# Ones through TensorE before x lands, block sums inside the fifth projection, the second batch transposed before the context, and four neighbouring tokens to a partition

## The chip, the cores and the metric

The kernel runs on one core of a Trainium2 chip (trn2). The metric is the device time of one execution in microseconds; what is compared is the median over runs. The profile is that of one execution.

## What is computed

A gated cross-attention block and a gated mixture of experts, for 2 batches of 512 tokens with 256 features, in float32:

```python
x = x + tanh(g_xattn) * attention(layernorm(x), ctx, ctx, mask, Wq, Wk, Wv, Wo, bo)  # 16 heads of 64
x = x + tanh(g_ffn) * ffn(layernorm(x), Wg, bg, W1, b1, W2, b2)                      # 8 experts

# attention: where mask is True the score becomes the most negative number, then softmax
# over 1024 context rows, so only keys beyond a batch's valid length are seen
# ffn: idx = argmax(softmax(x @ Wg + bg)); out = gelu(x @ W1[idx] + b1[idx]) @ W2[idx] + b2[idx]
```

The mask is the same for all query rows of a batch. A batch whose rows leave some keys unmasked needs only the 32-key blocks that hold those keys.

## The kernel before

The program is written engine by engine, with semaphores between them, so each engine's order is the order of its own code. x, the masks and the normed rows lie with 128 tokens on the partitions and a tile index beside them: tile q of batch b holds tokens 128 q to 128 q + 127, row p of it on partition p. A column `TOKEN` beside each row of x holds the token's number; the expert stage sorts whole rows (features, mean, variance, number) into chunks by expert with indirect DMAs, and writes results back to the row that the number names.

**Prologue.** SP's queue loads, in this order, x of batch 0 (L401), the query weights (L409), the mask of batch 0 (L405), x and mask of batch 1, the key and the value weights (L414, L415). GpSimd meanwhile writes constants: zeros for the identity, `eps`, `ones` (the second count of `ident_ready`), the identity, and more. VectorE (from L1052) takes statistics and the norm of batch 0's four tiles; TensorE transposes them (`xn_transposes(0)`, L1500) into two PSUM banks, of which ScalarE (L721) and VectorE (L1056) copy one each into `xnT`.

**Queries of batch 0.** TensorE then makes eight projections (`project_q(0, m)`, L1567), each of two calls of 128 rows by 512 columns, into PSUM banks 0 to 3 in turn. ScalarE copies the even ones out (L728), VectorE the odd ones (L992, `take_q`); from the fifth on, a projection waits for the copy of the one that used its bank, four before it. On ScalarE, the square root for batch 1's variance and the tanh of the gates stand between its copies of projections 0 and 2.

**The window.** VectorE reduces both masks to blocks of 32 keys (`any_visible`, L1000 to L1007); TensorE sums what the partitions found with one product against ones (`visit_sums`, L1507), placed with the b1 transposes (L1845) behind the third projection; VectorE turns the sums into the first visible block of each batch (`find_windows`, L1014 to L1027), releases `visit_ready`, and goes on to copy b1, to the statistics and the norm of batch 1 and to its remaining copies. SP waits for `visit_ready` and loads 160 context rows of each batch (L434, L435).

**Keys, values, attention.** If one window of 160 keys is enough for each batch (it is, here), every engine takes the branch `rest(False)`. TensorE transposes batch 0's context (`window_context(0)`, L1590 and L1591), then batch 1's normed rows (`xn_transposes(1)`), then projects keys (L1674), values (L1656, L1661), and works through scores (L1607), transposes of probabilities (L1623, L1630) and products with values (L1641, L1648). ScalarE copies the transposed context (L759), then batch 1's transposes (L883, L885). Batch 1's queries are projected in the last steps of batch 0's attention. The output projection (L1526), the routing and the experts (L1855, L1866, L1877) follow.

Of the kernel before, what the change touches and what calls it, by code (L numbers as in the profile page):

```python
# [26 lines left out]
I32 = mybir.dt.int32  # L27
U8 = mybir.dt.uint8
U16 = mybir.dt.uint16
P = 128  # L30
# [66 lines left out]
def flamingo_kernel(nc, x, ctx_in, mask, g_xattn, g_ffn, wq, wk, wv, wo, bo, wg, bg, w1, b1, w2, b2, out):  # L97
    B, N, D = x.shape
# [4 lines left out]
    E, _, I = w1.shape  # L103
# [5 lines left out]
    QT = N // P  # L109
    TT = B * QT  # L110
# [17 lines left out]
    RW = D + 4  # L128
    MEAN, VAR, RSTD, TOKEN = D, D + 1, D + 2, D + 3
# [6 lines left out]
    with ExitStack() as stack:  # L136
        def sb(name, shape, dt=F32):
            return stack.enter_context(nc.sbuf_tensor(name, shape, dt))

        def sem(name):  # L140
            return stack.enter_context(nc.semaphore(name))
# [14 lines left out]
        rows = sb("rows", [P, TT, RW])  # L156
# [4 lines left out]
        ones = sb("ones", [P, P])  # L161
# [95 lines left out]
        bank = [pair[:, i] for pair in (s_bank[0], s_bank[1], t_bank, o_bank) for i in range(2)]  # L257

        s_x = [sem(f"s_x{b}") for b in range(B)]
        s_wq = sem("s_wq")  # L260
        s_mask = [sem(f"s_mask{b}") for b in range(B)]
# [3 lines left out]
        ident_ready = sem("ident_ready")  # L265
# [133 lines left out]
        def _(sp):  # L399
            def load_x(b):  # L400
                sp.dma_start(x_sb[:, b * QT:(b + 1) * QT, :],  # L401
                             x[b].rearrange("(q p) d -> p q d", p=P)).then_inc(s_x[b], 16)

            def load_mask(b):
                sp.dma_start(mask_sb[:, b * QT:(b + 1) * QT, :],  # L405
                             mask[b].rearrange("(q p) k -> p q k", p=P)).then_inc(s_mask[b], 16)

            load_x(0)
            sp.dma_start(wq_sb[:], wq.rearrange("(c p) n -> p c n", p=P)).then_inc(s_wq, 16)  # L409
# [114 lines left out]
        def _(pool):  # L524
# [3 lines left out]
            for e in range(E):  # L528
# [2 lines left out]
            nc.gpsimd.affine_select(out=ident[:], in_=ident[:], compare_op=ALU.not_equal, fill=1.0, base=0,  # L531
                                    pattern=[[-1, P]], channel_multiplier=1).then_inc(ident_ready, 1)

            nc.gpsimd.iota(rows[:, :, TOKEN:RW].rearrange("p t o -> p (t o)").bitcast(I32), pattern=[[P, TT]], base=0,
                           channel_multiplier=1)
            nc.gpsimd.iota(tile_start[:], pattern=[[P, STEPS]], base=2 * P, channel_multiplier=0,
                           allow_small_or_imprecise_dtypes=True)
            nc.gpsimd.iota(chunk_row[:], pattern=[[CH * P, E]], base=0, channel_multiplier=0,
# [15 lines left out]
                                    pattern=[[1, P]], channel_multiplier=-1).then_inc(route_const, 1)  # L554
# [407 lines left out]
        def _(dve):  # L962
# [3 lines left out]
            def then(ins):  # L966

                steps[0] += 1
                ins.then_inc(dve_step, 1)
                dve.wait_ge(dve_step, steps[0])  # L970
# [18 lines left out]
            def take_q(b, m):  # L989

                dve.wait_ge(q_ps, b * M + m + 1)
                nc.vector.tensor_copy(q_sb[:, b, m, :], bank[m % 4]).then_inc(q_dve, 1)  # L992

            def any_visible(b):

                tiles_b = slice(b * QT, (b + 1) * QT)
                dve.wait_ge(s_mask[b], 16)
                for t in range(b * QT, (b + 1) * QT, 2):
                    pairs = mask_sb[:, t:t + 2, :].rearrange("p t k -> p (t k)").bitcast(U16)
                    last = nc.vector.tensor_reduce(rowmin[:, t:t + 2, :].rearrange("p t c -> p (t c)"),  # L1000
                                                   pairs.rearrange("p (n k) -> p n k", k=KB // 2), AX.X, ALU.min)
                then(last)
                then(nc.vector.tensor_scalar(rowmin[:, tiles_b], rowmin[:, tiles_b], 257.0, None, ALU.is_ge))
                nc.vector.tensor_reduce(blockmin[:, b], rowmin[:, tiles_b].rearrange("p q c -> p c q"), AX.X, ALU.min)
                then(nc.vector.tensor_reduce(fullrow[:, tiles_b], rowmin[:, tiles_b], AX.X, ALU.min))
                then(nc.vector.tensor_reduce(fullb[:, b:b + 1], fullrow[:, tiles_b], AX.X, ALU.max))
                nc.vector.tensor_tensor(visit_p[:, b], fullb[:, b:b + 1].broadcast_to([P, NB]), blockmin[:, b],  # L1007
                                        ALU.subtract).then_inc(visit_part, 1)

            def find_windows():  # L1010

                dve.wait_ge(route_const, 1)
                dve.wait_ge(visit_ps, 1)
                then(nc.vector.tensor_scalar(block_seen[:].rearrange("o b c -> o (b c)"), bank[6][0:1, 0:B * NB], -P + 0.5,  # L1014
                                             None, ALU.is_gt))
                nc.vector.tensor_tensor(block_first[:], block_seen[:], block_left[:].unsqueeze(1).broadcast_to([1, B, NB]),
                                        ALU.mult)
                then(nc.vector.tensor_tensor(block_last[:], block_seen[:],
                                             block_no[:].unsqueeze(1).broadcast_to([1, B, NB]), ALU.mult))
                nc.vector.tensor_reduce(window_first[:], block_first[:], AX.X, ALU.min)  # L1020
                then(nc.vector.tensor_reduce(window_last[:], block_last[:], AX.X, ALU.max))
                then(nc.vector.tensor_scalar(window_first[:], window_first[:], float(NB), float(NB - WB), ALU.add, ALU.min))
                nc.vector.tensor_copy(window[:], window_first[:])
                then(nc.vector.tensor_tensor(window_last[:], window_last[:], window_first[:], ALU.subtract))
                then(nc.vector.tensor_reduce(window_over[:], window_last[:], AX.X, ALU.max))
                nc.vector.tensor_scalar(one_each[:, 0:1], window_over[:], WB - 0.5, None, ALU.is_lt)
                nc.vector.tensor_scalar(one_each[:, 1:2], window_over[:], WB - 0.5, None, ALU.is_gt)\  # L1027
                    .then_inc(visit_ready, 1)
                dve.wait_ge(visit_ready, 1)
# [27 lines left out]
            any_visible(0)  # L1057
            any_visible(1)
            take_q(0, 1)
            find_windows()  # L1060
            dve.wait_ge(b1_ps, 1)
            nc.vector.tensor_copy(b1T[:].rearrange("p c e -> p (c e)"), bank[7][:, 0:IC * E]).then_inc(b1_ready, 1)
            dve.wait_ge(s_x[1], 16)
            variance(range(QT, TT))
            take_q(0, 3)
            norm(QT, TT, xn, ln_ready)
            for m in range(5, M, 2):
                take_q(0, m)
# [421 lines left out]
        def _(pe):  # L1490

            pe.sem_inc(later.ctxT_ps, 1)
            pe.wait_ge(ident_ready, E + 3)

            def xn_transposes(b):

                for i in range(QT):
                    pe.wait_ge(ln_ready, b * QT + i + 1)
                    for c in range(DC):
                        last = nc.tensor.transpose(bank[4 + c][:, i * P:(i + 1) * P],  # L1500
                                                   xn[:, b * QT + i, c * P:(c + 1) * P], ident[:])
                        if i == QT - 1:
                            last.then_inc(pro_ps, 1)

            def visit_sums():
                pe.wait_ge(visit_part, B)
                nc.tensor.matmul(bank[6][0:1, 0:B * NB], ones[:, 0:1], visit_p[:].rearrange("p b c -> p (b c)"),  # L1507
                                 start=True, stop=True).then_inc(visit_ps, 1)

            xn_transposes(0)  # L1510
            pe.wait_ge(s_wq, 16)
            pe.wait_ge(pro_act, 1)
            done = pe.alloc_register("pe_done")
# [43 lines left out]
            def project_q(b, m):  # L1557
                if m >= 4:
                    pe.wait_ge(q_dve if m % 2 else q_act, b * KU + m // 2 - 1)
                elif b > 0:  # L1560

                    pe.wait_ge(first.negm_ready, 4 * (b * PER - 1 + m // 2))
                for c in range(DC):
                    if b == 0 and m == 0 and c == 1:

                        pe.wait_ge(pro_dve, 1)
                    last = nc.tensor.matmul(bank[m % 4], wq_sb[:, c, m * P:(m + 1) * P],  # L1567
                                            xnT[:, c, b * N:(b + 1) * N], start=(c == 0), stop=(c == DC - 1))
                last.then_inc(q_ps, 1)
# [268 lines left out]

            for m in range(M):
                project_q(0, m)  # L1840
                if m == 2:
                    visit_sums()
                    pe.wait_ge(s_b1, 16)
                    for ic in range(IC):
                        last = nc.tensor.transpose(bank[7][:, ic * E:(ic + 1) * E], b1_rows[:, ic * P:(ic + 1) * P],  # L1845
                                                   ident[0:E, 0:E])
                    last.then_inc(b1_ps, 1)
# [79 lines left out]

            def rest(later_too):

                if later_too:  # L1930
                    context(first, 0, 0)
                else:
                    window_context(0)
                xn_transposes(1)
                for b in range(B):
                    if b > 0:
                        before_projection(0, later_too)
# [66 lines left out]
                with pe.If(pe.value_load(over_any[0:1, 0:1], min_val=0, max_val=1) > 0):  # L2004
# [3 lines left out]
                    for k in range(NV):  # L2008
                        with pe.If(used > k):
# [5 lines left out]
                            for c in range(DC):  # L2015
                                last = nc.tensor.matmul(bank[4][:, 0:I], sxT[:, k % 2, c * P:(c + 1) * P],
                                                        w1_sb[:, bass.ds(e, 1), c, :].rearrange("p e i -> p (e i)"),
                                                        start=(c == 0), stop=(c == DC - 1))
# [43 lines left out]
```

## Time and profile before

| what | us |
|---|---|
| median of 3 runs | 228.03 (227.6 to 228.96) |
| the profiled execution | 228.34 |
| its span, first to last instruction | 226.6 |
| TensorE busy with products | 195.6 (86%) |
| VectorE, ScalarE, GpSimd busy | 124.1, 103.9, 89.3 |

A busy time is a sum over stages with different limits; TensorE's is of pipelined products with modelled ends. The page cuts the span into 40 slices of 5.67 us. The chain of waits is followed back from the last instruction, so it shows at each moment what the end depended on. A float32 product shows as two instructions in the trace, a transpose as one.

### The profile page before, as it was taken

The page shows a single profiled execution, that of the slowest core. Times are in us where ns is not written, and L with a number is a line of the kernel's source. Part 1 is how long each engine was busy: PE and PEld are TensorE (multiplying, and loading weights), DVE is VectorE, ACT ScalarE, POOL GpSimd, SP SyncE. Part 2 cuts the span into 40 slices and gives each one's busy share as a digit, 9 for nine tenths or more (in the row PEclk, how much of TensorE's full clock was granted, in tenths as well). Part 3 has the DMA queues.
Part 4 walks back from the last instruction along what each step waited for, and adds up shares of the span by engine and source line. Part 5 has one row for each costly group of instructions (what it writes and reads, how often), then busy time and mean ns, then how long its engine had stood idle before and what let it go on. Part 6 is the DMA issues. An engine that isn't in the chain of part 4 may idle for free.

```text
span 226.6 us, 3916 instructions
## 1 busy us (share of the span) xinstructions
PE 195.6 (86%) x1236; PEld 140.6 (62%) x1236; DVE 124.1 (55%) x525; ACT 103.9 (46%) x372; POOL 89.3 (39%) x129
## 2 busy tenths in 40 slices
PE   0399899889999999999998899999999994289950
PEld 0244376547676544888956566758899992269940
DVE  0698623788997421342279899898243540044520
ACT  2110532799998114002267989976313441124410
POOL 6000450457667900000007995778100077322460
PEclk9999999999999999999999999999999998559995
DMA  3992385999997000820000115000000025400011
GB/s 104 360 389 99 104 327 167 338 303 317 279 253 232 1 0 3 277 93 0 0 4 5 65 31 185 4 0 0 4 0 0 0 73 153 121 32 13 32 49 21
DMA packets 21185, 25.16 MB, mean 111 GB/s; under 512 B 1875, under 2 KB 19741, under 8 KB 21024
## 3 DMA queue, kind: packets, MB, share of 16 engines
q1 hardware_dynamic: 19136, 22.51, 32.1%
q0 software_dynamic: 1152, 2.12, 2.8%
q8 instruction: 13, 0.21, 0.4%
q10 hardware_dynamic: 864, 0.15, 0.4%
q14 instruction: 20, 0.16, 0.2%
HBM read 14.14 MB, written 11.68 MB: 114 GB/s over the span
## 4 chain that ended last, share of the span: by engine, by line
PE 63%; ACT 15%; DVE 10%; another core or an unknown queue 3%; issue 3%; DMA 2%; POOL 1%; POOLq 0%; DVEq 0%; ACTq 0%
ACT probs L768 13%; PE o_bank L1526 12%; PE s_bank L1567 11%; PE s_bank L1866 7%; PE o_bank L1877 6%; PE o_bank L1648 4%; PE s_bank L1674 4%; DVE probs L1225 3%; PE s_bank L1607 3%; PE t_bank L1623 3%; DMA rows<-in_x_dram 2%; PE o_bank L1641 2%; PE s_bank L1855 2%; PE t_bank L1656 2%
## 5 line engine op out<-in xcount | busy, mean ns | idle before, releaser
L608 POOL TENSOR_TENSOR probs<-probs,r_col 128x512 f32<-128x512 f32 x32 | 33.3, 1042 | 66.4 <-DVE r_col L1236 65.2
L768 ACT ACTIVATE probs<-probs,negm_run 128x160 f32<-128x160 f32 x128 | 53.0, 415 | 6.9 <-DVE negm_run L1225 6.9
L1225 DVE CUSTOM_DVE_ANT_0 probs<-s_bank,maskneg 128x160 f32<-128x160 f32 x128 | 32.6, 321 | 2.3 <-PE s_bank L1607 2.3
L1567 PE MATMUL s_bank<-xnT,wq_sb 128*128 128x512 f32 x64 | 31.6, 646 | 1.3 <-ACT q_sb L728 0.7
L1526 PE MATMUL o_bank<-wo_sb,oT 128*128 128x256 f32 x128 | 28.6, 379 | 0.0
L1526 PEld LDWEIGHTS o_bank<-wo_sb,oT 128*128 128x128 f32 x128 | 23.9, 190 | 3.5 <-issue 0.5
L1877 PE MATMUL o_bank<-oT,k_sb 128*128 128x256 f32 x64 | 17.6, 401 | 7.6 <-ACT k_sb L869 6.1
L768 ACT ACTIVATION_READ_ACCUMULATOR probs<-probs,negm_run 128x1 f32 x128 | 23.9, 187 | 0.0
L1567 PEld LDWEIGHTS s_bank<-xnT,wq_sb 128*128 128x128 f32 x64 | 12.8, 207 | 17.1 <-issue 15.5
L587 POOL DMA_INDIRECT out_dram<-oT x16 | 15.8, 989 | 18.9 <-DVE oT L1174 16.7
L1607 PE MATMUL s_bank<-k_sb,q_sb 64*128 64x160 f32 x256 | 22.0, 311 | 0.0
L1174 DVE SCALAR_TENSOR_TENSOR oT<-o_bank,gate,oT 128x256 f32<-128x256 f32 x16 | 7.6, 483 | 24.9 <-PE o_bank L1877 13.7
L1607 PEld LDWEIGHTS s_bank<-k_sb,q_sb 64*128 64x128 f32 x256 | 17.9, 186 | 4.6 <-issue 4.0
L1623 PE MATMUL t_bank<-ident,probs 128*128 128x128 f32 x128 | 17.9, 280 | 1.8 <-issue 1.1
L1866 PE MATMUL s_bank<-k_sb,q_sb 128*128 128x128 f32 x128 | 18.8, 294 | 0.0
L1623 PEld LDWEIGHTS t_bank<-ident,probs 128*128 128x128 f32 x128 | 13.7, 141 | 7.8 <-issue 6.3
L869 ACT ACTIVATE k_sb<-s_bank,b1T 128x128 f32<-128x128 f32 x32 | 10.0, 364 | 18.0 <-PE s_bank L1866 10.4
L1866 PEld LDWEIGHTS s_bank<-k_sb,q_sb 128*128 128x128 f32 x128 | 17.3, 208 | 0.9 <-ACT k_sb L860 0.4
L572 POOL DMA_INDIRECT sorted_rows<-rows,place x8 | 8.0, 1005 | 24.0 <-DVE place L1118 22.3
L1648 PE MATMUL o_bank<-pT,v_sb 128*64 128x256 f32 x128 | 17.5, 393 | 0.0
L1877 PEld LDWEIGHTS o_bank<-oT,k_sb 128*128 128x128 f32 x64 | 11.4, 199 | 9.4 <-ACT k_sb L869 6.7
L992 DVE COPY q_sb<-s_bank 128x512 f32<-128x512 f32 x8 | 5.5, 686 | 14.5 <-PE s_bank L1567 14.5
(148 smaller groups left out, 282.0 us busy)
## 6 DMA issues: line engine op xcount, KB each, us to landing
sorted_rows<-empty_row SPq DMA_DIRECT2D x8, 1040.0 KB, 13.6
oT<-in_L_ffn_W_dram SPq DMA_DIRECT2D x1, 2048.0 KB, 18.7
q_sb<-in_L_ffn_W_dram SPq DMA_DIRECT2D x1, 2048.0 KB, 8.3
oT<-sorted_rows SPq DMA_DIRECT2D x1, 1040.0 KB, 5.8
oT<-sorted_rows SPq DMA_DIRECT2D x8, 130.0 KB, 2.1
rows<-in_x_dram SPq DMA_DIRECT2D x2, 512.0 KB, 7.7
wq_sb<-in_L_xattn_Wq_dram SPq DMA_DIRECT2D x1, 1024.0 KB, 8.3
mask_sb<-in_mask_BxSxS_bk_dram SPq DMA_DIRECT2D x2, 512.0 KB, 9.9
```

What stands on the lines that cost most here:

```text
L587: nc.gpsimd.indirect_dma_start(out=out_rows, in_=srow[g][:, p, 0:D], in_offset=None, out_offset=bass.IndirectOffsetOnAxis(ap=srow[g][:, p, ...
L608: nc.gpsimd.tensor_tensor(window_wide(u), window_wide(u), r.rearrange("p i h -> p (i h)") .unsqueeze(2).broadcast_to([P, 4, WIDE]), ALU.mult)
L768: last = nc.scalar.activation(window_part(u, i, h), window_part(u, i, h), ACT.Exp, bias=negm_run[at], scale=-1.0, accum_out=l_run[at])
L869: last = nc.scalar.activation(hT[:, p % 2, at], hT_bank(p)[:, at], ACT.Gelu, bias=bias(ic))
L1225: nc.vector.tensor_tensor_reduce(window_part(u, i, h), s_bank[u % 2][:, h, i * CK:i * CK + WK], maskneg[:, q, 0:WK], -SCALE, LARGEST, ALU. ...
L1526: last = nc.tensor.matmul(bank[6 + tt % 2][:, 0:D], oT[:, b, m, q * P:(q + 1) * P], wo_sb[:, m, :], start=(m == 0), stop=(m == M - 1))
L1567: last = nc.tensor.matmul(bank[m % 4], wq_sb[:, c, m * P:(m + 1) * P], xnT[:, c, b * N:(b + 1) * N], start=(c == 0), stop=(c == DC - 1))
L1607: last = nc.tensor.matmul(s_bank[u % 2][:, h, i * CK:i * CK + WK], q_sb[head_rows[h], b, m, q * P:(q + 1) * P], k_sb[head_rows[h], m, 0:WK ...
L1623: last = nc.tensor.transpose(bank[4 + a][:, h * HALF + i * P:h * HALF + (i + 1) * P], window_wide(u)[:, 2 * i + h, :], ident[:])
L1648: last = nc.tensor.matmul(o_bank[head_rows[h], a, 0:HALF], v_sb[:, 0, at * DH:(at + 1) * DH], wide_pT[:, a, h, :], start=False, stop=True)
L1866: last = nc.tensor.matmul(hT_bank(e)[:, ic * P:(ic + 1) * P], w1_sb[:, e, c, ic * P:(ic + 1) * P], sxT[:, e % 2, c * P:(c + 1) * P], start ...
L1877: last = nc.tensor.matmul(bank[6 + p % 2][:, 0:D], hT[:, p % 2, ic * P:(ic + 1) * P], weights(ic), start=(ic == 0), stop=(ic == IC - 1))
```

## The change

The loads of x and of the masks give each partition four neighbouring tokens instead of four that lie 128 apart, and the token numbers follow. TensorE makes 16 products of `ones` with `ones` as soon as `ones` is written, and two more behind the first batch's transposes; their results are overwritten. The block sums move from behind the third projection to between the two calls of the fifth, the b1 transposes from behind the third to behind the fifth. VectorE copies the fourth projection ahead of the window search instead of behind the second batch's statistics. In `rest`, the second batch's normed rows are transposed ahead of the context and not behind it; ScalarE's order of copies stays.

```diff
--- before.py
+++ after.py
@@ -399,11 +399,11 @@
         def _(sp):
             def load_x(b):
                 sp.dma_start(x_sb[:, b * QT:(b + 1) * QT, :],
-                             x[b].rearrange("(q p) d -> p q d", p=P)).then_inc(s_x[b], 16)
+                             x[b].rearrange("(p q) d -> p q d", q=QT)).then_inc(s_x[b], 16)
 
             def load_mask(b):
                 sp.dma_start(mask_sb[:, b * QT:(b + 1) * QT, :],
-                             mask[b].rearrange("(q p) k -> p q k", p=P)).then_inc(s_mask[b], 16)
+                             mask[b].rearrange("(p q) k -> p q k", q=QT)).then_inc(s_mask[b], 16)
 
             load_x(0)
             sp.dma_start(wq_sb[:], wq.rearrange("(c p) n -> p c n", p=P)).then_inc(s_wq, 16)
@@ -531,8 +531,8 @@
             nc.gpsimd.affine_select(out=ident[:], in_=ident[:], compare_op=ALU.not_equal, fill=1.0, base=0,
                                     pattern=[[-1, P]], channel_multiplier=1).then_inc(ident_ready, 1)
 
-            nc.gpsimd.iota(rows[:, :, TOKEN:RW].rearrange("p t o -> p (t o)").bitcast(I32), pattern=[[P, TT]], base=0,
-                           channel_multiplier=1)
+            nc.gpsimd.iota(rows[:, :, TOKEN:RW].rearrange("p t o -> p (t o)").bitcast(I32), pattern=[[N, B], [1, QT]],
+                           base=0, channel_multiplier=QT)
             nc.gpsimd.iota(tile_start[:], pattern=[[P, STEPS]], base=2 * P, channel_multiplier=0,
                            allow_small_or_imprecise_dtypes=True)
             nc.gpsimd.iota(chunk_row[:], pattern=[[CH * P, E]], base=0, channel_multiplier=0,
@@ -1057,12 +1057,12 @@
             any_visible(0)
             any_visible(1)
             take_q(0, 1)
+            take_q(0, 3)
             find_windows()
             dve.wait_ge(b1_ps, 1)
             nc.vector.tensor_copy(b1T[:].rearrange("p c e -> p (c e)"), bank[7][:, 0:IC * E]).then_inc(b1_ready, 1)
             dve.wait_ge(s_x[1], 16)
             variance(range(QT, TT))
-            take_q(0, 3)
             norm(QT, TT, xn, ln_ready)
             for m in range(5, M, 2):
                 take_q(0, m)
@@ -1490,6 +1490,15 @@
         def _(pe):
 
             pe.sem_inc(later.ctxT_ps, 1)
+
+            def keep_busy(count):
+
+                for _ in range(count):
+                    nc.tensor.matmul(bank[0][:, 0:P], ones[:], ones[:], start=True, stop=True)
+
+
+            pe.wait_ge(ident_ready, 2)
+            keep_busy(16)
             pe.wait_ge(ident_ready, E + 3)
 
             def xn_transposes(b):
@@ -1508,6 +1517,7 @@
                                  start=True, stop=True).then_inc(visit_ps, 1)
 
             xn_transposes(0)
+            keep_busy(2)
             pe.wait_ge(s_wq, 16)
             pe.wait_ge(pro_act, 1)
             done = pe.alloc_register("pe_done")
@@ -1561,6 +1571,8 @@
 
                     pe.wait_ge(first.negm_ready, 4 * (b * PER - 1 + m // 2))
                 for c in range(DC):
+                    if b == 0 and m == 4 and c == 1:
+                        visit_sums()
                     if b == 0 and m == 0 and c == 1:
 
                         pe.wait_ge(pro_dve, 1)
@@ -1838,8 +1850,7 @@
 
             for m in range(M):
                 project_q(0, m)
-                if m == 2:
-                    visit_sums()
+                if m == 4:
                     pe.wait_ge(s_b1, 16)
                     for ic in range(IC):
                         last = nc.tensor.transpose(bank[7][:, ic * E:(ic + 1) * E], b1_rows[:, ic * P:(ic + 1) * P],
@@ -1927,11 +1938,11 @@
 
             def rest(later_too):
 
+                xn_transposes(1)
                 if later_too:
                     context(first, 0, 0)
                 else:
                     window_context(0)
-                xn_transposes(1)
                 for b in range(B):
                     if b > 0:
                         before_projection(0, later_too)
```

## Rows read from the trace of the kernel before

**Rows 1.** The page's second part: TensorE's granted clock in 40 slices, tenths.
```profile
PEclk9999999999999999999999999999999998559995
```

**Rows 2.** Timeline of weight loads: start, us, engine, line, operation, count, idle before.
```profile
16.62 0.34 PEld L1567 LDWEIGHTS s_bank<-xnT,wq_sb 128*128 128x128 f32 x1 [0.52 <-issue]
17.24 0.19 PEld L1567 LDWEIGHTS s_bank<-xnT,wq_sb 128*128 128x128 f32 x1 [0.28 <-issue]
17.67 0.19 PEld L1567 LDWEIGHTS s_bank<-xnT,wq_sb 128*128 128x128 f32 x1 [0.24 <-issue]
```

**Rows 3.** Timeline of TensorE's products, first 30 us.
```profile
8.79 1.94 PE L1500 MATMUL t_bank<-ident,pT 128*128 128x128 f32 x8 [8.79 <-DVE pT L986]
11.37 8.18 PE L1567 MATMUL s_bank<-xnT,wq_sb 128*128 128x512 f32 x12 [0.64 <-ACT xnT L721]
...
25.99 3.70 PE L1567 MATMUL s_bank<-xnT,wq_sb 128*128 128x512 f32 x8 [0.68 <-ACT q_sb L728]
```

**Rows 4.** The chain that ended last, first 45 us: start, us, what.
```profile
0.79 5.02 DMA rows<-in_x_dram
...
10.55 0.59 ACT xnT L721
11.14 0.23 issue
...
21.89 1.32 DVE stats L974 x4
...
23.97 1.28 ACT L837
...
25.99 3.70 PE s_bank L1567 x8
...
30.41 1.02 PE t_bank L1500 x8
31.43 4.35 PE s_bank L1674 x32
```

**Rows 5.** Timeline of VectorE, first 20 us.
```profile
8.23 1.38 DVE L986 TENSOR_SCALAR pT<-rows 128x256 f32<-128x256 f32 x4
...
11.37 2.33 DVE L1000 TENSOR_REDUCE rowmin<-mask_sb 128x64 f32<-128x1024 uint16 x2
...
18.44 0.68 DVE L992 COPY q_sb<-s_bank 128x512 f32<-128x512 f32 x1
19.86 0.21 DVE L1014 TENSOR_SCALAR block_seen<-o_bank 1x64 f32<-1x64 f32 x1 [0.74 <-PE o_bank L1507]
```

**Rows 6.** Timeline of TensorE's products in the expert stage, 183 to 208 us.
```profile
183.34 1.06 PE L1866 MATMUL s_bank<-k_sb,q_sb 128*128 128x128 f32 x8
...
196.85 2.08 PE L1877 MATMUL o_bank<-oT,k_sb 128*128 128x256 f32 x4 [6.06 <-ACT k_sb L869]
...
201.04 2.07 PE L1866 MATMUL s_bank<-k_sb,q_sb 128*128 128x128 f32 x8
```

**Rows 7.** Busy time by microsecond there; the third column from the end is the granted clock.
```profile
190.00:191.00 1.00, 0.79 (x4) 0.36 (x2) 0.48 (x1) 0.00 (x0) 0.69 (x2) 1.00 0.23 78
191.00:192.00 1.00, 0.00 (x0) 0.00 (x0) 0.00 (x0) 0.00 (x0) 0.73 (x1) 0.53 0.86 230
...
204.00:205.00 1.00, 1.00 (x7) 1.00 (x7) 0.00 (x0) 0.04 (x1) 0.00 (x0) 0.64 0.00 0
```

**Rows 8.** Timeline of GpSimd, first microseconds.
```profile
0.95 0.20 POOL L527 MEMSET ones<- 128x128 f32 x1
```

**Rows 9.** Half-microseconds (last column GB/s), and the first mask's load, issued at 1.85.
```profile
3.00:3.50 0.50, 0.00 (x0) 0.00 (x0) 0.00 (x0) 0.00 (x0) 0.50 (x3) 1.00 0.67 156
15.00:15.50 0.50, 0.50 (x2) 0.25 (x1) 0.50 (x1) 0.34 (x1) 0.00 (x0) 1.00 1.01 401
...
DMA to landing us min/median/max: 9.4/9.4/9.4
```

**Rows 10.** Busy time of L1623's transposes alone in the attention; granted clock third last.
```profile
48.80:50.90 2.10, 1.15 (x8) 1.00 1.08 314
```

## The prediction

> **What bounds the kernel now.** I read the page's slices first, then the chain that ended last over the first 45 us, then VectorE's, TensorE's and the weight loads' timelines of that stretch, because nearly all of the change lies before the keys are projected. After that point the kernel works on the same tiles in the same order, so a shift of that point shifts the end.
>
> The slices say 9 or more for TensorE's clock everywhere but near slices 34 to 36 and at the end [rows 1]. At the start this is misleading: in the first projections the weight loads come 0.85 us apart and last 0.34 us up to 16.62, and from the next on, at 17.24, they come 0.43 us apart and last 0.19 [rows 2]. So the products themselves show TensorE at its lower level (1.2 GHz) until about 17.0 and at the upper one (2.4 GHz) from there. Dense products had begun at 11.37 [rows 3]: 5.6 us at half speed, with little but eight transposes before.
>
> The chain: x lands 5.02 us after its issue, its norm and transposes follow, ScalarE copies them at 10.55, and TensorE projects from 11.37. Then the chain leaves TensorE: the window search on VectorE, the statistics of the second batch at 21.89, ScalarE's table load at 23.97 (1.28 us), its copy of the third projection, and only then the seventh projection at 25.99 [rows 4]. The seventh needs the bank of the third; that copy stands on ScalarE behind the square root of the second batch's variance and the tanh. TensorE was idle 0.68 us for it already [rows 3]. VectorE is the longer road: from 11.37 it reduces two masks until 18.5 and waits 0.74 us for the block sums before it searches the windows [rows 5]. The projections have almost no slack to give away: a faster TensorE mainly arrives early at the seventh.
>
> The third thing to see is what an idle stretch does to the clock. TensorE worked last at 190.79 (196.85 less 6.06) [rows 6]; the granted clock is 1.00 in the microsecond from 190, 0.53 in the next, and 0.64 from 204 on its way up [rows 7], that is, it fell at about 191.1 and rose at about 204.7. After dense products resumed at 201.04 it stayed at the lower level for 3.7 us more.
>
> **The change part by part**, against the profiled execution (228.34, span 226.6; the median of the runs is 228.03, 0.3 lower, so I add the sum to the median).
>
> (a) *Products of ones ahead.* The ones exist at 1.15 [rows 8]. Sixteen float products are 32 instructions, as a projection's two calls show as four. Eight such instructions take 2.07 us at the lower level and 1.06 at the upper [rows 6], so 32 take 8.3 or 4.2 us, and end between 7.2 and 8.2 if the clock rises after 3.7 or 5.6 us of them, the two durations above. The first transposes are wanted at 8.79 less the gain of (b), 7.6. Both prices hold a last product's tail, which 32 in a row pay once, so I cost them at nothing, hidden by the wait for x; without that cover, with the clock rising only at their end, they delay the transposes by 1.9 us (9.5 less 7.6). The two further products after the transposes fit in the 0.64 us wait for ScalarE's copy [rows 3].
>
> What it buys: the norm ends at 9.61 [rows 5], its transposes at 10.73 at the lower level [rows 3]. At the upper one eight take 1.02 instead of 1.94 us [rows 3, 4] and follow the norm's own pace, so they end at about 10.15: 0.55 earlier. TensorE gains all of that and afterwards 2.8 us more on the projections. VectorE gains less: its mask reduction also needs the first mask, which lands at 1.85 + 9.4 = 11.25 [rows 9], against a start at 11.37 [rows 5]. Bounds 0.1 (the mask lands no earlier) and 0.55; I take 0.3, since the mask's pieces grow as well. On the chain: -0.3.
>
> (b) *Partitions hold four neighbouring tokens.* Bytes are the same, the pieces of x and mask grow from 1 KB to 4 KB, so SP issues the same seven loads with fewer pieces in two of its shapes; x, the first query weight, the mask and all behind them keep their order. No row shows x in this form. In x's stretch DMA moved 156 GB/s; 401 GB/s is what weights with 4 KB rows reach [rows 9]. At those rates 512 KB take 3.3 or 1.3 us, so the landing comes 0 to 2.0 us earlier. I take 1.2, a bit over the middle: the form is that of the faster row, the place (the first transfer, with ScalarE's small ones beside it) that of the slower. On the chain: -1.2. The weights and the mask follow on the same queue and move along. Reordering tokens leaves each expert's count per batch as it was; the scatters, the gathers and the output rows keep number and size. I cost them at nothing; if order in memory mattered it would show in the wait of 6.06 us for sorted rows [rows 6], in either direction.
>
> (c) *Block sums in the fifth projection, the fourth's copy ahead of the window search.* The copy took 0.68 for the second projection, and takes the place of the 0.74 us wait [rows 5]: -0.1 (0 to -0.1). It no longer fills the wait for the square root, but nobody waits for VectorE there. With TensorE fast, 4.5 projections of 1.75 us (3.70 for two with their tail [rows 4]) bring the sums to 18.6 - 1.2 = 17.4, when the mask reductions end (18.5 - 1.2 - 0.3 = 17.0) and before that copy does, so the sums cost VectorE nothing. The b1 transposes move one and a half projections back; VectorE asks for them after 2 us of search.
>
> (d) *Second batch ahead of the context.* Before, the copy of the transposed context ran behind 1.02 us of the second batch's transposes, and the keys' projection began at 31.43, 5.44 after the seventh projection [rows 4]. Now nothing stands between. A copy of 512 columns took 0.59 and its reader came 0.23 later [rows 4]; this one has 320 columns. I take +0.75 (0.6 to 0.85). The context itself is no cover: SP asks for it right after the search, and the seventh projection waits for a longer chain from that same search.
>
> (e) *Where TensorE's lead goes.* Projections start at 11.37 - 1.2 - 0.55 = 9.6. Six at 1.75, and 0.5 for sums and b1, end at 20.6. The seventh is released at 25.99 - 1.2 - 0.3 - 0.1 = 24.4. TensorE stands idle for some 3.8 us, where it idled 0.68. The clock fell 0.3 us into the idle time after 190.79 [rows 6, 7], so I expect it to fall here, and the seventh and eighth projections, the transposes and the first key projections to run at the lower level. Dense work at that level lasted 5.6 us at the start and 3.7 us after 201.04; half of it is lost: 2.8 or 1.85. I take 2.8, the row with the same projections. On the chain: +2.8.
>
> Against this stands a rule of the Trainium skill, "TensorE: Matmul & The Clock Gate", section "Why this matters for your kernels": warm up with matmuls first, and leave no long idle gaps between bursts. Its first half is what the change follows, its second what the change breaks; by the first half alone the sum would lack (e).
>
> Sum: -0.3 - 1.2 - 0.1 + 0.75 + 2.8 = +1.95; 228.03 + 1.95 = 230.0.
>
> **The rivals.**
>
> *The clock survives the wait* (not slower). The place is the idle stretch before the seventh projection. For it: TensorE kept its upper level over the 0.68 us. Against: 3.8 us is far more than the 0.3 after 190.79. Then (e) is nothing and the sum is -0.85: 227.2. It decides from the point where TensorE's idle time is short enough, for instance if the search takes less of VectorE than I think.
>
> *x lands as early as its bytes allow and the clock recovers soon.* (b) at -2.0 and (e) at 1.85: -0.3 - 2.0 - 0.1 + 0.75 + 1.85 = +0.2: 228.2, no change. For it: the pieces have the form of the 401 GB/s row. Against: the load is the first one, beside small ones.
>
> *The ones do not carry over to the projections*, so the change does not do what it says. Between the ones and the first projection there are about 2 us of waiting and transposes. If the clock falls in them, the projections begin at 11.37 - 1.2 = 10.2 at half speed, and the sums, now one and a half projections later, come after 4.5 of 1.75 us and the 2.8 us lost: at 20.9, the search at 21.2 instead of 19.86. The seventh projection moves by +1.3, TensorE still idles over 3 us before it, and with (d) and (e) the sum is 1.3 + 0.75 + 2.8 = +4.85: 232.9. Against: from 48.8 to 50.9, with 1.15 of 2.10 us in transposes, the clock stayed at 1.00 [rows 10]. The Trainium skill, same page, section "Part 4: PE-mode transpose", says that transposes do not count as busy time for the gate; by that rule this rival would be the likely one, and [rows 10] speaks against it without excluding it.
>
> **How the numbers follow.** Forecast 0.50 (230.0; its own range 229.0 to 231.2 from the bounds of (b) and (e)); clock survives 0.18; early landing and short fall 0.17; ones lost 0.08; the rest, anything behind the keys, 0.07 to both sides. The range 227.2 to 231.8 takes in the forecast, both better cases at their middles and an x that lands no earlier (+1.2), and leaves out the ones lost and half of the tails of the rest. A measurement of this kernel can tell about 0.5%, 1.14 us, from no change. Faster by more: the clock survives with x at 1.6 or better, 0.12 with part of the rest: 0.15. Within: the rest of that rival, nearly all of the third case, a little of the forecast: 0.29. Slower: 0.56.
>
> **What would show it.** (a) transposes of the first batch about 0.13 apart and no weight load of 0.34 in the first six projections; (b) VectorE's first statistics at 4.6 rather than 5.83; (c) no idle time before the search; (d) a wait of TensorE for the context's copy; (e) idle time of 3 to 4 us before the seventh projection, released by ScalarE's copy, and weight loads of 0.34 behind it. The prediction is wrong if the seventh projection starts less than 2 us after the sixth ends, if it runs at the upper level, or if x lands before 3.8.

## The result, and the profile after

The change makes the kernel slower: the ratio to the kernel before is 1.0133, interval 1.0073 to 1.0193, about 3 us. The medians of all executions, 232.46 against 227.81 us, stand 2.0% apart, since the ratio leaves out executions more than 1.5% above the fastest of their kernel, half of this one's. The profile below is of one of the longer executions (233.07 us, span 230.8); a second profile of the same kernel, of 226.87 us, is experiment e9, and the two are read together. Absolute times differ between the chips, so experiments are compared by ratios.

The chain of waits of the changed kernel, start, us, what, answers to [rows 4]:

```profile
0.78 6.41 DMA rows<-in_x_dram
...
21.61 0.22 DVE block_seen L1014
...
25.72 1.28 ACT L837
...
27.21 0.48 ACT q_sb L728
...
27.74 5.40 PE s_bank L1579 x8
33.14 0.87 PE t_bank L1509 x8
...
34.83 0.43 ACT ctxT L759
...
35.40 4.59 PE s_bank L1686 x32
```

TensorE's timeline of the kernel before has the keys' first instruction at 31.27; its chain in [rows 4] shows them from 31.43, where the transposes ahead of them end.

```profile
31.27 4.51 PE L1674 MATMUL s_bank<-ctxT,wk_sb 128*128 128x160 f32 x32
```

The keys begin at 35.40 instead of 31.27, 4.1 later, and the span is 4.2 longer: nearly all of the loss lies ahead of the keys. From their start to the end 195.3 us pass before and 195.4 after. The loss can be read off in four pieces. x lands 1.4 later (7.19 against 5.81). From there to the window search (`find_windows`, L1014) 14.4 us pass instead of 14.05, so 0.4 more. From the search to the seventh projection nothing changes: 6.13 us in both. From the seventh projection to the keys 7.66 us pass instead of 5.28, of which 1.7 are in the two projections (5.40 against 3.70) and 0.7 in the new order behind them. 1.4 + 0.4 + 0 + 2.4 = 4.2.

TensorE's timeline, with the idle time before an entry in brackets, answers to [rows 3]:

```profile
1.21 6.79 PE L1497 MATMUL s_bank<-ones 128*128 128x128 f32 x32 [1.21 <-POOL first_w L529]
10.17 1.60 PE L1509 MATMUL t_bank<-ident,pT 128*128 128x128 f32 x8 [2.17 <-DVE pT L986]
...
12.42 8.88 PE L1579 MATMUL s_bank<-xnT,wq_sb 128*128 128x512 f32 x18
21.23 0.27 PE L1516 MATMUL o_bank<-visit_p,ones 128*1 128x64 f32 x2
...
27.74 5.40 PE L1579 MATMUL s_bank<-xnT,wq_sb 128*128 128x512 f32 x8 [3.05 <-ACT q_sb L728]
...
35.40 4.59 PE L1686 MATMUL s_bank<-ctxT,wk_sb 128*128 128x160 f32 x32 [0.67 <-ACT ctxT L759]
```

The ones run and end at 8.0, but x is late, and TensorE waits 2.17 us for the first transposes. The projections come early to the seventh and wait 3.05 us there for ScalarE's copy, where they waited 0.68. The last line is the price of the new order: the keys wait for the copy of the context.

Busy times by stretch (PE, PEld, DVE, ACT, POOL, then granted clock, DMA share, GB/s), beside [rows 7]:

```profile
10.00:11.00 1.00, 0.83 (x6) 0.62 (x6) 1.00 (x4) 0.00 (x0) 0.00 (x0) 0.92 1.09 347
11.00:14.00 3.00, 3.00 (x10) 2.12 (x9) 2.19 (x3) 0.58 (x1) 0.00 (x0) 0.50 1.06 393
14.00:15.00 1.00, 1.00 (x3) 0.39 (x2) 0.96 (x2) 0.00 (x0) 0.00 (x0) 0.87 1.01 401
...
27.00:28.00 1.00, 0.26 (x1) 0.26 (x2) 0.93 (x3) 0.99 (x3) 0.49 (x1) 0.96 0.14 38
28.00:31.00 3.00, 3.00 (x4) 1.11 (x4) 0.00 (x0) 0.17 (x1) 2.92 (x2) 0.50 0.67 206
31.00:32.00 1.00, 1.00 (x3) 0.45 (x2) 0.00 (x0) 0.58 (x1) 1.00 (x1) 0.84 1.07 349
```

The clock fell twice that it did not fall before: late in the microsecond from 10, in the transposes behind the first wait, and at about 27.9, when the seventh projection had just begun. Each time the granted clock was 0.50 behind it, the lower of its two levels (1.2 GHz).

Last, the third part of the page (packets, MB, share), and the issue of the first load on SP's queue. Of the two kernels, before:

```profile
q1 hardware_dynamic: 19136, 22.51, 32.1%
...
0.79 0.44 SPq L401 DMA_DIRECT2D rows<-in_x_dram  x1
```

and after:

```profile
q1 hardware_dynamic: 18368, 22.51, 31.7%
...
0.78 0.66 SPq L401 DMA_DIRECT2D rows<-in_x_dram  x1
```

768 packets are gone. Two masks of 512 pieces of 1 KB that become 128 pieces each lose just 768, so x lost none. Its tile in SBUF is a slice of rows 260 numbers long (256 features, then mean, variance and so on), so four neighbouring tokens are one piece in memory but four in SBUF. And its issue takes longer, not shorter.

### The profile page after: what moved, and what is told of

It reads as the page before. It is cut to its first block, busy times and chain, and to the rows that moved or that the text cites. A ratio compares the mean times of both kernels' runs of the same rounds, so it can differ in the third digit from the quotient of the medians.

```text
span 230.8 us, 3988 instructions
## 1 busy us (share of the span) xinstructions
PE 202.8 (88%) x1272; PEld 147.3 (64%) x1272; DVE 124.2 (54%) x525; ACT 103.8 (45%) x372; POOL 89.3 (39%) x129
## 4 chain that ended last, share of the span: by engine, by line
PE 64%; ACT 15%; DVE 10%; issue 3%; DMA 3%; another core or an unknown queue 2%; POOL 1%; POOLq 0%; DVEq 0%; ACTq 0%
ACT probs L768 12%; PE s_bank L1579 12%; PE o_bank L1536 12%; PE s_bank L1877 7%; PE o_bank L1888 6%; PE s_bank L1686 4%; PE o_bank L1660 4%; DVE probs L1225 3%; PE s_bank L1619 3%; PE t_bank L1635 3%; DMA rows<-in_x_dram 3%; PE o_bank L1653 2%; PE s_bank L1866 2%; PE t_bank L1668 1%
```

## The experiments

There are three suspected causes of the loss: x lands later, the idle time ahead of the seventh projection costs the clock, and the copy of the context is no longer covered. The seventh projection itself is held, by this account, by ScalarE's order. The rivals to them: x's landing only varies from execution to execution; the clock does not matter, since the late release of the seventh projection sets the time; the window search bounds everything. Each recorded expectation numbers or letters its own theories.

| run | what | ratio to before | interval |
|---|---|---|---|
| after | the change | 1.0133 | 1.0073 to 1.0193 |
| e9 | the change again, other chip | 1.0216 | 1.0165 to 1.0268 |
| e1 | layout alone | 1.0051 | 1.0021 to 1.0082 |
| e11 | x's layout alone | 1.0045 | 1.0013 to 1.0077 |
| e12 | masks' layout alone | 1.0033 | 0.9988 to 1.0078 |
| e2 | change without layout | 1.0092 | 1.0039 to 1.0145 |
| e3 | change, ones in the idle time | 1.0118 | 1.0073 to 1.0163 |
| e7 | change without ones | 1.0219 | 1.0181 to 1.0257 |
| e10 | change with 28 ones ahead | 1.0126 | 1.0064 to 1.0189 |
| e8 | change, context first | 1.0150 | 1.0121 to 1.0178 |
| e4 | change, tanh later | 0.9970 | 0.9937 to 1.0004 |
| e5 | before, tanh later | 0.9961 | 0.9924 to 0.9998 |
| e6 | old layout, tanh later, context first | 0.9883 | 0.9842 to 0.9925 |

**e1: the layout alone** (against before)

```diff
-                             x[b].rearrange("(q p) d -> p q d", p=P)).then_inc(s_x[b], 16)
+                             x[b].rearrange("(p q) d -> p q d", q=QT)).then_inc(s_x[b], 16)
...
-                             mask[b].rearrange("(q p) k -> p q k", p=P)).then_inc(s_mask[b], 16)
+                             mask[b].rearrange("(p q) k -> p q k", q=QT)).then_inc(s_mask[b], 16)
...
-.bitcast(I32), pattern=[[P, TT]], base=0, channel_multiplier=1)
+.bitcast(I32), pattern=[[N, B], [1, QT]], base=0, channel_multiplier=QT)
```

> The kernel before with the new layout of x, masks and token numbers and nothing else. In the changed kernel x landed 1.4 us later than before, not 1.2 earlier, and only 768 packets less were moved, as many as the two masks lose. Theory 1, x keeps its 1 KB pieces (its rows in SBUF are 260 numbers apart) and its landing only varies from run to run: x lands between 5.2 and 7.2, and the time is that of before within 0.5%. Theory 2, four neighbouring tokens to a partition slow the first load: x lands at about 7.2 here too, and the time is 1.4 us (0.6%) above before.

Measured: 1.0051 (1.0021 to 1.0082); x lands 6.20 us after its issue, and the seventh projection starts at 27.10 instead of 25.99:

```profile
0.78 6.20 DMA rows<-in_x_dram
```

The layout by itself costs about 0.5%, by theory 2's figures. Its seventh projection starts 1.1 us later than before, which is 0.5%.

**e2: the change without the layout** (e1's diff taken back)

> The changed kernel with the old layout of x, masks and token numbers. Theory 1 (the landing only varies): same time as the changed kernel, 1.0 to 1.3% above before, x anywhere between 5.2 and 7.2. Theory 2 (the layout slows the load): x lands at about 5.8, VectorE's search and the seventh projection come 1.4 us earlier than in the changed kernel, and the time is about 0.6% above before instead of 1.3%.

Measured: 1.0092 (1.0039 to 1.0145). In its profile VectorE's first statistics begin at 5.73 instead of 7.21, and the clock holds from the ones to the seventh projection, which it reaches after 3.49 us of idle time, to fall then:

```profile
25.60 5.40 PE L1579 MATMUL s_bank<-xnT,wq_sb 128*128 128x512 f32 x8 [3.49 <-ACT q_sb L728]
```

The profile fits theory 2, the interval holds both, so the time tells nothing apart here.

**e3: ones in the idle time** (against the change; `at` is the PSUM bank)

```diff
-            def keep_busy(count):
+            def keep_busy(count, at=0):
...
+                if m == 5:
+                    keep_busy(12, 4)
```

> The changed kernel with 12 more products of ones between the sixth and the seventh projection, 2.7 us of work in 3 us of idle time. Theory A, the idle time costs the clock: the granted clock stays 1.00 through the seventh and eighth projections, they take 3.7 us instead of 5.4, and the time falls by 1.7 us against the changed kernel, to some 0.5% above before. Theory B, the seventh projection's late release alone costs the time: no change against the changed kernel, or 0.1 to 0.3 us more where the products run over.

```profile
24.34 2.84 PE L1497 MATMUL t_bank<-ones 128*128 128x128 f32 x24
27.55 3.70 PE L1579 MATMUL s_bank<-xnT,wq_sb 128*128 128x512 f32 x8 [0.38 <-ACT q_sb L728]
...
33.51 4.58 PE L1686 MATMUL s_bank<-ctxT,wk_sb 128*128 128x160 f32 x32 [0.67 <-ACT ctxT L759]
...
27.00:30.00 3.00, 2.62 (x8) 1.00 0.54 149
```

Measured: the two projections take 3.70 us again and the clock stays at 1.00, as theory A says. From the seventh projection to the keys 5.96 us pass (33.51 - 27.55) instead of 7.66: the 1.7 us are gone from the path. The time is 1.0118 (1.0073 to 1.0163), where theory A had some 0.5% above before. It lies 0.15% below the first figure of the change, which is no difference, and 1.0% below the second (e9). So the trace shows what a fall of the clock costs, and the time leaves theory B open: the clock does not fall in every execution (e9), and it still fell behind the first ones in this profile.

**e4: the tanh later** (against the change, on ScalarE)

```diff
                 take_q(0, m)
-                if m == 0:
+                if m == 2:
                     std1(1)
```

> The changed kernel with one move on ScalarE: the second batch's square root and the tanh come behind the copy of the third projection (ordinal, m = 2) and not ahead of it. Theory C, that copy is all that holds the seventh projection: it starts right behind the sixth, some 3 us earlier, at full clock; keys begin at 31 instead of 35.4, and the time is about 4 us below the changed kernel, 1% below before. Theory D, the search is the bound whatever ScalarE does: the context's landing or the second batch's norm (both come 3.5 to 4 us after the search) takes the place of the wait, TensorE waits there instead, and the time falls by 1 us or less.

```profile
22.11 5.42 PE L1579 MATMUL s_bank<-xnT,wq_sb 128*128 128x512 f32 x12
27.37 1.04 PE L1509 MATMUL t_bank<-ident,pT 128*128 128x128 f32 x8
...
29.79 4.58 PE L1686 MATMUL s_bank<-ctxT,wk_sb 128*128 128x160 f32 x32 [0.67 <-ACT ctxT L759]
```

Measured: 0.9970 (0.9937 to 1.0004), 1.6% below the change, as theory C says; against before it is 0.3% and not told from none, where 1% was expected. Projections six to eight run without a wait at the upper level; the keys begin at 29.79, with x nearly as late as in the change (6.29 us). Neither the context nor the second batch's norm held TensorE. The same kernel still waits for the context's copy.

In every profile without this move, 6.12 or 6.13 us pass from the search to the seventh projection, however early TensorE is ready: ScalarE's square root waits for the second batch's statistics, which come behind the search.

**e5: the tanh later in the kernel before** (e4's diff, against before)

> The kernel before with one move on ScalarE: the second batch's square root and the tanh behind the copy of the third projection (m = 2). With the move in the changed kernel the time fell by some 3.7 us. Theory C, what the move gives is the idle time it removes, and before that was only 0.68 us: 0.7 us faster than before, 0.3%. Theory E, the move is worth as much here as there: 3 us or more, over 1.3% faster than before, and the other parts of the change are worth nothing.

```profile
29.80 4.51 PE L1674 MATMUL s_bank<-ctxT,wk_sb 128*128 128x160 f32 x32
```

Measured: 0.9961 (0.9924 to 0.9998), 0.4%: theory C. The move gives what idle time there is to remove, and the kernel before had little. It is also as fast as e4, so beside this move the rest of the change, taken as a whole, gave nothing that these intervals can tell.

**e6: the old layout, the tanh later, the context first** (against the change: e4's diff, e1's taken back, and)

```diff
-                xn_transposes(1)
                 if later_too:
                     context(first, 0, 0)
                 else:
                     window_context(0)
+                xn_transposes(1)
```

> The changed kernel with the old layout, the move on ScalarE, and the context transposed first again: what is left of the change is the ones, the block sums' and the fourth copy's places. If the three reasons add up, x lands at 5 instead of 6.3 us (1.3 us), TensorE doesn't wait 0.67 us for the context's copy, and with the changed kernel's gain by the move the time is 2 us below that of the move alone: 1.2 to 1.4% below before. If they don't add, the context's landing holds the keys (it was asked for 3.6 us after the search began): no better than the move alone, 0.3% below before.

```profile
0.79 6.70 DMA rows<-in_x_dram
...
23.19 5.42 PE L1579 MATMUL s_bank<-xnT,wq_sb 128*128 128x512 f32 x12
...
30.18 4.51 PE L1686 MATMUL s_bank<-ctxT,wk_sb 128*128 128x160 f32 x32
```

Measured: 0.9883 (0.9842 to 0.9925), 1.2% below before and the fastest of all. The keys have no wait ahead of them. One expectation missed: in this profile x landed late although its order is the old one. And the profile does not show where the time is gained: its keys begin at 30.18, in e5 at 29.80 and in e4 at 29.79. x may land early in other executions of it; that is not shown.

**e7: the change without ones**

```diff
-            pe.wait_ge(ident_ready, 2)
-            keep_busy(16)
...
-            keep_busy(2)
```

> The changed kernel without the 18 products of ones. If the ones buy clock for the projections: the first projections run at the lower level for 3.4 to 6.8 us from about 12.7, the block sums come 1.5 to 3 us later than at 21.2, the search and the seventh projection as much, the idle time before the seventh is the same length or shorter, and the time is 1.5 us or more above the changed kernel, 1.9% above before. If the mask reductions on VectorE set the search anyhow: within 0.5 us of the changed kernel.

```profile
12.60 9.53 PE L1576 MATMUL s_bank<-xnT,wq_sb 128*128 128x512 f32 x18 [0.64 <-ACT xnT L721]
22.06 0.27 PE L1514 MATMUL o_bank<-visit_p,ones 128*1 128x64 f32 x2
```

Measured: 1.0219 (1.0181 to 1.0257), 0.9% above the first measurement of the change and equal to the second. The nine calls ahead of the block sums take 9.53 us, in the change 8.88, in e9 7.96. So in the profiles the ones buy up to 1.6 us of projection, and where they buy little the search waits for the sums. Whether they buy time, these two figures of the change leave open.

**e8: the change with the context first** (e6's diff against the change)

> The changed kernel with the context transposed ahead of the second batch, as before. Theory: the new order leaves the copy of the transposed context without cover; undone, TensorE's 0.67 us wait before the keys is gone and the time falls by 0.7 us. Rival: the context has not landed when the eighth projection ends, so the wait comes back ahead of its transposes: no change or slower.

```profile
27.95 5.40 PE L1579 MATMUL s_bank<-xnT,wq_sb 128*128 128x512 f32 x8 [3.06 <-ACT q_sb L728]
...
34.93 4.51 PE L1686 MATMUL s_bank<-ctxT,wk_sb 128*128 128x160 f32 x32
```

Measured: the keys begin 6.98 us after the seventh projection, in the change 7.66: 0.68 less, and no wait for the context. In the time, 1.0150 (1.0121 to 1.0178), 0.3% cannot be told from the change.

**e9: the change again**

> The changed kernel once more, word for word, beside the runs of this call. If the first profile of it was typical: x lands at 7.0 to 7.2, the clock falls before the projections and again before the seventh, the seventh and eighth take about 5.4 us, the time is 1.2 to 1.6% above before. If it was a disturbed one: x lands below 6 and the time is within 1% of before.

```profile
1.21 5.58 PE L1497 MATMUL s_bank<-ones 128*128 128x128 f32 x32 [1.21 <-POOL first_w L529]
10.01 1.32 PE L1509 MATMUL t_bank<-ident,pT 128*128 128x128 f32 x8 [3.22 <-DVE pT L986]
...
12.08 7.96 PE L1579 MATMUL s_bank<-xnT,wq_sb 128*128 128x512 f32 x18 [0.30 <-ACT xnT L721]
...
26.50 3.70 PE L1579 MATMUL s_bank<-xnT,wq_sb 128*128 128x512 f32 x8 [3.06 <-ACT q_sb L728]
...
8.00:12.00 4.00, 1.77 (x12) 1.29 (x12) 3.03 (x13) 0.89 (x2) 0.00 (x0) 1.00 1.07 374
23.00:27.00 4.00, 0.94 (x3) 0.30 (x2) 3.25 (x13) 2.75 (x5) 0.73 (x1) 1.00 0.22 58
27.00:30.00 3.00, 3.00 (x8) 1.28 (x7) 0.00 (x0) 0.59 (x1) 2.92 (x2) 1.00 0.88 262
```

Measured: 1.0216 (1.0165 to 1.0268). But the profiled execution was the fastest of its six, 226.87 us, where the others took 229.2 to 231.0. x landed as late as in the first profile (6.24 us), the idle times are the same (3.22 and 3.06 us), and the clock fell at neither place: both expectations missed. Its keys begin at 32.46, 2.94 earlier than in the first profile. Of these, 1.7 lie in the seventh and eighth projections and 1.2 ahead of the search (20.37 against 21.61). So the same program loses or keeps some 3 us, nearly all of it by whether the clock falls.

**e10: 28 ones ahead instead of 16**

```diff
-            keep_busy(16)
+            keep_busy(28)
```

> The changed kernel with 28 products of ones ahead of x instead of 16. In the changed kernel they ended at 8.0, the transposes began at 10.2, and the clock fell at 10.9. Theory: it fell for want of work in between; with 12 more, ending at about 10, it stays at 1.00 from its first rise to the idle time before the seventh projection, the block sums come about 1 us earlier than in the changed kernel (20.2 instead of 21.2), and the time falls by 0.5 to 1 us. Rival: transposes cost the clock whatever runs before them: it falls within 2 us of their end, and the sums come no earlier, or later where the ones hold up the transposes.

```profile
1.21 7.87 PE L1497 MATMUL s_bank<-ones 128*128 128x128 f32 x56 [1.21 <-POOL first_w L529]
10.04 1.32 PE L1509 MATMUL t_bank<-ident,pT 128*128 128x128 f32 x8 [0.96 <-DVE pT L986]
...
20.00 0.27 PE L1516 MATMUL o_bank<-visit_p,ones 128*1 128x64 f32 x2
...
26.52 5.40 PE L1579 MATMUL s_bank<-xnT,wq_sb 128*128 128x512 f32 x8 [3.06 <-ACT q_sb L728]
...
8.00:12.00 4.00, 2.84 (x22) 2.19 (x20) 3.03 (x12) 0.89 (x2) 0.00 (x0) 1.00 1.07 375
27.00:28.00 1.00, 1.00 (x4) 0.46 (x3) 0.00 (x0) 0.00 (x0) 0.92 (x2) 0.98 0.41 119
28.00:29.00 1.00, 1.00 (x3) 0.48 (x2) 0.00 (x0) 0.05 (x1) 1.00 (x1) 0.50 0.96 266
```

Measured: 1.0126 (1.0064 to 1.0189). With 0.96 us of idle time ahead of the transposes the clock holds through them, the sums come at 20.00, 1.2 earlier than in the first profile, and it falls only behind the wait for the seventh projection. That is what the theory says, but in e9 the clock held over 3.22 us of idle time with 16 ones, so one profile of each does not show that the 12 more did it. The time is not told from the first measurement of the change, and 0.9% below the second, with intervals that overlap.

**e11 and e12: x's layout alone, the masks' alone** (the lines of e1's diff for x and the token numbers; the line for the masks)

> The kernel before with the new layout of x and of the token numbers alone, masks as before (all rows of a batch's mask are equal, so their place does not matter for the output). If x's own new order of pieces makes it land late: x lands at 7.0 and its issue on SP's queue takes 0.66 instead of 0.44 us, the time is 0.5% above before. If the masks queued behind it do: 5.8, and the time of before.

> The kernel before with the new layout of the masks alone, x as before. If x's own order is what delays x: x lands at 5.8, the masks a little earlier than before for their larger pieces, and the time is that of before or up to 0.2% less. If the masks' larger pieces delay x, which is served beside them: 7.0 and 0.5% above before.

Of e11 and then e12, the issue and the landing of x:

```profile
0.79 0.66 SPq L401 DMA_DIRECT2D rows<-in_x_dram  x1
0.79 6.22 DMA rows<-in_x_dram
```

```profile
0.79 0.44 SPq L401 DMA_DIRECT2D rows<-in_x_dram  x1
0.79 6.66 DMA rows<-in_x_dram
```

Measured: e11 1.0045 (1.0013 to 1.0077), x 6.22 us after its issue: x's own order is enough for the late landing and the 0.5% of e1. e12 1.0033 (0.9988 to 1.0078), unclear, and its profile fits neither expectation, with x late in the old order as in e6. Over all profiles the new order landed after 6.2 to 6.4 us in each of nine, the old one after 4.9 to 5.1 in three and 6.7 in two (e6, e12). So the landing does vary by itself in the old order, and the new order gives up the early one; why it does, and what decides between the two landings of the old order, stays open.

## Why the prediction came out as it did

The side was right and the size came near: 230.0 on 228.03 is 0.9%, the measured ratio 1.3% with 0.7 to 1.9 in its interval. The second measurement, 2.2%, and the first profile, 233.07 us, lie above the range that I gave. That the size came near was partly luck: one step of the sum was wrong in sign by some 2.5 us, another too large by 1.1 or more, and the two errors pull opposite ways. The seventh projection, forecast for 24.4, 1.6 earlier than before, came 0.5 later in e9 (26.50) and 1.75 later in the first profile (27.74).

(b) *failed.* I had x land 1.2 us earlier for pieces of 4 KB. The pieces did not grow, as the packets of the page show, and x landed 1.2 to 1.4 us later than in the profile before (e1, e11 and the first profile of the change); the old order has a later landing too (e6, e12). I had looked at the memory side of the load alone; the row length of the tile in SBUF stood in the code.

(a) *held in part.* The ones ended at 6.8 to 8.0 (forecast 7.2 to 8.2) and held up nothing. That they would carry over to the projections held in e2, e9 and e10 only; in the change's first profile and in e3, e4, e6 and e8 the clock fell between the ones and the projections. So the first profile went by the rival that I gave 0.08: the search at 21.6 (that rival: 21.2), the seventh projection 1.75 later (1.3), 233.07 us (232.9). It was priced too low in chance. In the cost of the lost ones it was too high: the block sums came 1.5 us later than in e9 (21.44 in e8 against 19.98), not late by the whole 2.8, and x's late landing made up for it. My error in (b) may stand behind it, since x at 4.6 would have left a short wait, and e2, with x at 5.73, kept the clock. But e9 kept it over 3.22 us of idle time, so the length of the wait alone does not decide.

The Trainium skill, "TensorE: Matmul & The Clock Gate", section "Part 4: PE-mode transpose", holds that a transpose does not count as busy for the gate in the way that a product does. In e10 the clock stayed at 1.00 over 0.96 us of idle time and 1.32 us of transposes; that speaks against it without excluding it, and no run here separates the two further.

(c) *held where the clock did.* From x's statistics to the search, before takes 14.03 us (19.86 - 5.83), e9 13.32, e10 13.32, the first profile of the change 14.40 and e8 14.80. Forecast for (a) and (c) together was 0.4 less; it is 0.7 less at best and 0.8 more where the sums are late.

(d) *held.* 0.75 forecast; the wait is 0.67, and undoing it shortened the stretch by 0.68 (e8). The time does not show it. The 5.44 us that I read from the chain for this stretch are 5.28 in TensorE's timeline; the estimate does not rest on them.

(e) *held in kind, not in every execution, and too large in size.* Idle time of 3.8 us was forecast, 3.05 measured. The clock fell there in the profiles of the change, e2, e7, e8 and e10. It did not fall 0.3 us into the idle time, as I had it from the expert stage: it stood at 1.00 through all of it, and fell 0.2 to 1.4 us after the seventh projection had begun. The two projections took 5.40 instead of 3.70: 1.7 us, where I took 2.8 from the start of the kernel. The other row that I had, 1.85, was the better one. The rival that the clock survives happened too: in e9 the seventh projection ran at the upper level, one of my own signs of a wrong prediction. It is not a case of the kernel but of the execution. The Trainium skill, "TensorE: Matmul & The Clock Gate", section "Why this matters for your kernels", asks for no long idle gaps between bursts. e3, where the gap was filled and the projections took 3.70 us, agrees; e9, with the gap and 3.70 us, shows that the gap does not always cost.

With measured terms the sum reads: x +1.2 to +1.4, search -0.7 to +0.8, new order +0.7, clock 0 or +1.7, that is 1.2 to 4.6 us; e9's keys come 1.2 later than before, those of the first profile 4.1, and the first ratio makes it 3.0.

That the projections were not the bound, and that the seventh hangs on ScalarE's square root and tanh, is what e4 shows. That the lead of the ones is then worth something rests on e6 against e5 (0.9883 against 0.9961) alone, and their profiles do not show where the difference arises.

## What to carry to other kernels

Ahead of speeding an engine up, find the next thing it will wait for, and move that first: here one move on ScalarE turned a loss of 1.3% into none, and with the old layout and order into a gain of 1.2%. A lead that ends in idle time can be lost twice: in five of six profiles with 3 us or more of it ahead of the seventh projection, the clock fell behind it, at a price of 1.7 us. Count a load's pieces on both of its sides: here the padded rows of the tile left x's pieces at 1 KB.

## What the runs showed that I had not expected

The same program with the same idle time ahead of the seventh projection lost its clock in one profile (3.05 us) and kept it in another (e9, 3.06 us); in e10 the fall came at about 27.97, 1.4 us after work had resumed at 26.52. The first load of the kernel lands at one of two times in its old order, 4.9 to 5.1 or 6.7 us after its issue, with the same packets.
